# Second attention of a gated cross-attention kernel: the turning of the probabilities and their product with the values take later places in TensorE's slot

## The chip, the cores and the metric

The kernel runs on one core of a Trainium2 chip. A core has a matrix engine (TensorE; PE in the profile, its weight loads are PEld), VectorE (DVE), ScalarE (ACT), GpSimd (POOL) and SyncE (SP), which issues the transfers. Each engine works through its own instructions in program order, and the engines wait for each other on semaphores. The metric is the device time of one execution in microseconds.

## The reference

The model is four layers, each a cross attention and a feed-forward block, each added to x through a gate. All act on 64 sequences of 64 tokens with 128 features. The change lies in the attention of the second layer:

```python
def _L1_xattn_ref(q, kv, x_seqlens, Wq, Wk, Wv, Wo, q_norm_w, k_norm_w):
    DIM, HEADS, HEAD_DIM = (128, 16, 64)
    ...
    qh = rms_norm(qh, q_norm_w)          # qh = q @ Wq, per head
    kh = rms_norm(kh, k_norm_w)          # kh = kv @ Wk, per head
    mask = (jnp.arange(s, dtype=jnp.int32)[None, :] < x_seqlens[:, None])[:, None, None, :]
    scores = jnp.einsum('bhld,bhsd->bhls', qh, kh) * (1.0 / np.sqrt(HEAD_DIM))
    scores = jnp.where(mask, scores, NEG_INF)
    attn = jax.nn.softmax(scores, axis=-1)
    o = jnp.einsum('bhls,bhsd->bhld', attn, vh)
    o = o.transpose(0, 2, 1, 3).reshape(b, l, HEADS * HEAD_DIM)
    return o @ Wo
...
x = x + jnp.tanh(g_xattn[1]) * _L1_xattn_ref(_layernorm(x, axis=-1), ctx_1024, _lenS2, ...)
```

## The kernel before

The whole model is one program; its stages follow each other. The second attention is `l1_xattn`, from about 827 to 1311 us of the profiled span. Its work is cut into 64 slots. A slot is one tile of 128 tokens (two sequences) and eight of the sixteen heads, so two slots make a tile and four slots a pair of tiles. The value and output weights are multiplied into one matrix per head at the start, so that the projected values already have the output's 128 features.

The order on every engine is written out by hand, in a function `slot(g, j)` for each: `g` counts eight slots, `j` is the slot within them. The stage is pipelined over three slots. In slot s an engine does

- for n = s: the projections of queries and keys (`project_q` L1410, `project_k` L1416), their squares (ScalarE, L1549 and L1554), sums (VectorE, L1639 and L1644), the power -1/2 (GpSimd, L1351 and L1360) and the scaling (VectorE, `l1x_nm_q` L1649, `l1x_nm_k` L1655);
- for m = s - 1: the turning of the scaled queries and keys (`turn_q` L1434, `turn_k` L1442) and the copies out (ScalarE, L1559 and L1565), the mask and the scores (`mask_scores` L1452, `scores` L1465), the projection of the values in two halves, one per sequence (`project_v(…, 0)` and `project_v(…, 1)`, both L1423, copied out by `copy_v`, L1572), the maximum, the subtraction and the exponential (L1665, L1670 and on ScalarE `exp` L1579);
- for p = s - 2: the sums and reciprocals (VectorE, L1675 and L1678), the scaling of the probabilities (GpSimd, L1364), their turning (`turn_probs` L1474), the copy out (ScalarE, `copy_pT` L1584) and the product with the values (`values` L1490).

Some slots have more. Below, slot 0, 1, 2 or 3 is the slot's number modulo four. In slot 0 TensorE also turns the normalised x of an earlier pair (L250). In slot 1 GpSimd copies the next pair of inputs between the two powers (L1341, L1342). In slot 2 VectorE adds a pair's result to x and measures it (L1683, L216, L225), between the reciprocals and the sums of squares, and GpSimd takes its power. In slot 3 VectorE applies the norm.

The queries and the probabilities are turned in the same PSUM bank, `turn0`; `turn_probs` therefore waits until the queries of this slot have been copied out, and `turn_q` of the next slot until the probabilities have been. `prob` and `probT` have one buffer each, `vo` has two. The next projection into `proj_q` waits for `l1x_nm_q` of the slot before, that into `proj_k` for `l1x_nm_k`.

Of the kernel before, what the change touches and what calls it, by code (L numbers as in the profile page):

```python
# [78 lines left out]
def count(n):  # L79

    return n + 1
# [1186 lines left out]
def l1_xattn(core, nc, d):  # L1268

    H, HD, U = 16, 64, 8  # L1270
# [5 lines left out]
    with ExitStack() as ctx:  # L1276
# [39 lines left out]
        def lagging(g, j, lag):  # L1316
            back, j = divmod(j - lag, U)
            return g + back, j

        def live(g):  # L1320
            return not isinstance(g, int) or 0 <= g < GROUPS
# [4 lines left out]
        with nc.Block() as block:  # L1326
# [66 lines left out]
            def _(pe):  # L1393
# [25 lines left out]
                def project_v(g, j, b):  # L1419
                    n, h, at = U * g + j, j % 2, j // 2 % 2 * P + b * SEQ  # L1420
                    after(pe, vo_ready, 2 * n + b)
                    for a in range(2):
                        ins = nc.tensor.matmul(proj_v[a * SEQ:(a + 1) * SEQ, :], cs[:, j // 4, at:at + SEQ], wvo[:, h, a, :],  # L1423
                                               start=True, stop=True)
                    ins.then_inc(v_done, 1)
# [43 lines left out]
                def turn_probs(n):  # L1469
                    pe.wait_ge(prob_ready, count(n + 1))  # L1470
                    pe.wait_ge(qT_ready, count(at_most(n + 2, U * GROUPS)))
                    after(pe, pT_ready, n)
                    for c in range(C):
                        ins = nc.tensor.transpose(turn0[:, c * P:(c + 1) * P],  # L1474
                                                  prob[:, 2 * c:2 * c + 2, :].rearrange("p a k -> p (a k)"),
                                                  core.const("ident"))
                    ins.then_inc(p_turned, 1)
# [17 lines left out]
                def slot(g, j):  # L1495
                    if live(g):
                        project_q(g, j)
                    h, i = lagging(g, j, 1)
                    if live(h):
                        turn_q(U * h + i)  # L1500
                    if live(g):
                        project_k(g, j)
                    if isinstance(g, int) and g == 0 and j == 0:
                        fold_weights()
                    h, i = lagging(g, j, 1)
                    if live(h):
                        turn_k(U * h + i)
                    h, i = lagging(g, j, 2)
                    if live(h):
                        turn_probs(U * h + i)  # L1510
                    if j % 4 == 0:
                        h, i = lagging(g, j, 8)
                        if live(h):
                            after(pe, ns.ready, 2 * h + i // 4)
                            norm_tensor(core, nc, pe, ns, 2 * h + i // 4, norm_bank, 2)
                    h, i = lagging(g, j, 1)
                    if live(h):
                        mask_scores(h, i)
                        project_v(h, i, 0)
                        scores(h, i)  # L1520
                    h, i = lagging(g, j, 2)
                    if live(h):
                        values(h, i)
                    h, i = lagging(g, j, 1)
                    if live(h):
                        project_v(h, i, 1)

                for g in range(2):
                    for j in range(U):
# [9 lines left out]
            def _(act):  # L1539
# [41 lines left out]
                def copy_pT(n):  # L1581
                    act.wait_ge(p_turned, count(n + 1))
                    after(act, pv_done, n)
                    nc.scalar.activation(probT[:, :, :], turn0[:, :].rearrange("p (c q) -> p c q", c=C), ACT.Copy)\  # L1584
                        .then_inc(pT_ready, 1)

                def slot(g, j):
                    if live(g):
                        square_q(U * g + j)
                    h, i = lagging(g, j, 1)  # L1590
                    if live(h):
                        copy_qT(U * h + i)
                    if live(g):
                        square_k(U * g + j)
                    if isinstance(g, int) and g == 0 and j == 0:
                        copy_folded()
                    h, i = lagging(g, j, 1)
                    if live(h):
                        copy_kT(U * h + i)
                    h, i = lagging(g, j, 2)  # L1600
                    if live(h):
                        copy_pT(U * h + i)
                    if j % 4 == 0:
                        h, i = lagging(g, j, 8)
                        if live(h):
                            norm_scalar(core, nc, act, ns, 2 * h + i // 4, norm_bank, 2)
                    h, i = lagging(g, j, 1)
                    if live(h):
                        copy_v(h, i, 0)
                        exp(U * h + i)  # L1610
                        copy_v(h, i, 1)

                for g in range(2):
                    for j in range(U):
# [1631 lines left out]
```

## Time and profile before

| | us |
|---|---|
| median of three runs (2171.03 to 2174.78) | 2173.85 |
| the profiled execution | 2175.49 |
| its span, from the first to the last instruction | 2173.69 |
| TensorE busy in the span | 1925.7 |
| VectorE busy | 1558.8 |
| ScalarE busy | 821.0 |
| GpSimd busy | 729.3 |

In the profile a time is counted from the start of the span. TensorE's instructions overlap: the next starts while the last still drains, so a step's cost is the distance from its start to the next step's start, and not its duration. A weight load that is not hidden behind the work ahead starts at the same time as its multiplication and makes that step longer. "128\*64" beside an instruction is the part of the array that it uses: rows times columns. A bracket at a row's end is the engine's idle time before it and what ended it.

### The profile page before, as it was taken

The numbers are of one execution on the slowest core, as the hardware profiler recorded it, in microseconds if no ns is written. First come the engines' busy times: TensorE is split into PE (matmuls) and PEld (weight loads), VectorE is DVE, ScalarE is ACT, GpSimd is POOL, SyncE is SP. The second block draws the span as 40 slices with busy tenths as digits, with TensorE's granted clock in tenths as the row PEclk, the third lists the DMA queues.
The fourth block names the chain that finished last, engine by engine and source line by source line (L and its number), as shares of the span: only waits on it lengthen the run. The fifth ranks groups of instructions, "written<-read, shape, count | busy, mean of one in ns | idle before, by whom it ended". The sixth has DMA issues, their size and how long they took to land. (4 is left out here: it accounts for less than half of the span.)

```text
span 2173.7 us, 41664 instructions
## 1 busy us (share of the span) xinstructions
PE 1925.7 (89%) x14275; PEld 1026.0 (47%) x14275; DVE 1558.8 (72%) x3191; ACT 821.0 (38%) x1491; POOL 729.3 (34%) x967
## 2 busy tenths in 40 slices
PE   4659998998998987999999998969997999979965
PEld 2544444444444444555555554436663444436631
DVE  4767868878877865777777775756774666658978
ACT  3632012012012014666666663315652222225645
POOL 4551112112112105676666764454730000022301
PEclk8559999999999999999999998989998999999976
DMA  4302122122132141000000000000002533311001
GB/s 112 137 29 60 43 57 59 36 61 59 33 65 59 30 107 65 2 2 1 0 0 0 0 2 1 1 8 14 14 6 74 129 88 96 91 33 19 15 1 39
DMA packets 60079, 89.66 MB, mean 41 GB/s; under 512 B 23720, under 2 KB 42024, under 8 KB 55472
## 3 DMA queue, kind: packets, MB, share of 16 engines
q1 hardware_dynamic: 59952, 88.04, 16.5%
q8 instruction: 71, 1.16, 0.2%
q14 instruction: 56, 0.46, 0.1%
HBM read 80.85 MB, written 2.97 MB: 39 GB/s over the span
## 5 line engine op out<-in xcount | busy, mean ns | idle before, releaser
L916 POOL TENSOR_TENSOR l0f_v<-l0f_val,l0f_top 64x256 f32<-64x256 f32 x128 | 78.2, 611 | 488.4 <-DVE l0f_val L1191 479.9
L1021 PE MATMUL l0f_acc<-l0f_z,w_all 128*128 128x512 f32 x512 | 228.8, 609 | 15.0 <-DVE l0f_z L1229 15.0
L970 PE MATMUL l0f_work<-w_all,l0f_xs 128*128 128x512 f32 x384 | 183.5, 600 | 15.3 <-DVE l0f_val L1186 14.6
L241 POOL TENSOR_SCALAR var_eps<-mean_var 128x4 f32<-128x4 f32 (+1 forms) x64 | 14.6, 228 | 462.7 <-DVE mean_var L225 460.8
L1021 PEld LDWEIGHTS l0f_acc<-l0f_z,w_all 128*128 128x128 f32 x512 | 99.1, 195 | 144.0 <-issue 123.9
L1423 PE MATMUL l1x_proj_v<-l1x_wvo,l1x_cs 128*64 128x512 f32 x512 | 134.9, 605 | 0.1
L1191 DVE COPY_PREDICATED l0f_val<-l0f_oh,l0f_work 128x512 f32<-128x512 int32 x160 | 116.8, 730 | 23.7 <-PE l0f_work L970 7.5
L2828 DVE TENSOR_TENSOR l2f_hu<-l2f_act_g,l2f_pu 128x512 f32<-128x512 f32 x104 | 71.2, 684 | 66.8 <-ACT l2f_act_g L2754 65.4
L2754 ACT ACTIVATE l2f_act_g<-l2f_pg 128x512 f32<-128x512 f32 x104 | 61.5, 594 | 149.4 <-PE l2f_pu L2695 141.5
L2703 PE MATMUL l2f_acc<-l2f_hid,w_all 128*128 128x512 f32 x208 | 107.4, 598 | 10.3 <-DVE l2f_hid L2834 10.3
L2694 PE MATMUL l2f_pg<-xnT_all,w_all 128*128 128x512 f32 x208 | 108.7, 605 | 0.0
L1229 DVE TENSOR_TENSOR l0f_z<-l0f_oT,l0f_first_mask 128x512 f32<-128x512 f32 x128 | 87.2, 691 | 29.1 <-PE l0f_acc L1021 22.8
L2430 ACT ACTIVATE a_probT<-a_pT 128x512 f32<-128x512 f32 x128 | 76.3, 596 | 83.6 <-PE a_pT L2315 83.5
L970 PEld LDWEIGHTS l0f_work<-w_all,l0f_xs 128*128 128x128 f32 x384 | 66.1, 189 | 88.2 <-issue 31.3
L2695 PE MATMUL l2f_pu<-xnT_all,w_all 128*128 128x512 f32 x208 | 107.1, 596 | 0.0
L1351 POOL TENSOR_TENSOR l1x_rs_q<-l1x_ms_q,minus_half 128x8 f32<-128x8 f32 x64 | 104.8, 1637 | 5.7 <-POOL l1x_ms_q L1347 0.8
L1360 POOL TENSOR_TENSOR l1x_rs_k<-l1x_ms_k,minus_half 128x8 f32<-128x8 f32 x64 | 104.8, 1637 | 5.3
L1229 DVE TENSOR_TENSOR l0f_z<-l0f_oT,w_all 128x512 f32<-128x512 f32 x128 | 88.6, 692 | 21.2 <-PE l0f_acc L1021 20.8
L1364 POOL TENSOR_TENSOR l1x_prob<-l1x_prob,l1x_inv 128x512 f32<-128x512 f32 x64 | 66.7, 1043 | 101.5 <-DVE l1x_inv L1678 101.5
L2516 DVE TENSOR_REDUCE a_mx<-a_score 128x16 f32<-128x1024 f32 x64 | 77.6, 1213 | 28.6 <-PE a_score L2301 27.6
L1649 DVE TENSOR_TENSOR l1x_nm_q<-l1x_proj_q,l1x_rs_q 128x512 f32<-128x512 f32 x64 | 44.3, 692 | 70.7 <-POOL l1x_rs_q L1351 70.7
L1141 ACT ACTIVATE xn<-l0f_acc 128x512 f32<-128x512 f32 x8 | 4.8, 597 | 238.2 <-PE l0f_acc L1021 238.2
(389 smaller groups left out, 4418.6 us busy)
## 6 DMA issues: line engine op xcount, KB each, us to landing
l0f_first_mask<-onehots SPq DMA_DIRECT2D x32, 512.0 KB, 5.8
w_all<-onehots SPq DMA_DIRECT2D x32, 512.0 KB, 11.8
w_all<-combination SPq DMA_DIRECT2D x40, 256.0 KB, 5.0
w_all<-in_weights SPq DMA_DIRECT2D x1, 4640.0 KB, 16.7
l0x_m_b<-running_max SPq DMA_DIRECT2D x16, 256.0 KB, 4.5
w_all<-combination SPq DMA_DIRECT2D x16, 224.0 KB, 4.5
w_all<-combination SPq DMA_DIRECT2D x16, 192.0 KB, 4.1
w_all<-combination SPq DMA_DIRECT2D x16, 160.0 KB, 4.1
```

The lines of the kernel that those rows point to most:

```text
L916: nc.gpsimd.tensor_tensor(v2[a * SEQ:(a + 1) * SEQ, t % 2, b, :, :], val[r, t % 2, :, :].rearrange("p (c a) k -> p c a k", a=2)[:, :, a, : ...
L970: nc.tensor.matmul(value_banks[e % 3][:, :], xs[:, t * P:(t + 1) * P], ve[:, e, :], start=True, stop=True).then_inc(ve_done, 1)
L1021: nc.tensor.matmul(acc[:, :], oe[:, n % E, n // E, :], z[:, n % Z, :], start=(n == 0), stop=(n == C * E - 1)).then_inc(acc_done, 1)
L1191: nc.vector.copy_predicated(val[:, t % 2, :, :], m_e, w3).then_inc(pick_done, 1)
L1229: nc.vector.tensor_tensor(z[:, n % Z, :], oT[:, n // E, :], masks[n // E][:, n % E, :], ALU.mult)\
L1351: nc.gpsimd.tensor_tensor(rs_q[:, :], ms_q[:, 1, :], core.half[:, 0:HU], ALU.pow).then_inc(rs_q_done, 1)
L1360: nc.gpsimd.tensor_tensor(rs_k[:, :], ms_k[:, 1, :], core.half[:, 0:HU], ALU.pow).then_inc(rs_k_done, 1)
L1423: ins = nc.tensor.matmul(proj_v[a * SEQ:(a + 1) * SEQ, :], cs[:, j // 4, at:at + SEQ], wvo[:, h, a, :], start=True, stop=True)
L2516: nc.vector.tensor_reduce(mx[:, t % 2, :], score[t % 2][:, :].rearrange("p (h k) -> p h k", h=H), AX.X, ALU.max).then_inc(max_done, 1)
L2694: nc.tensor.matmul(pg[n % 3][:, :], wg[:, c * P:(c + 1) * P], x_of(g), start=True, stop=True)
L2695: nc.tensor.matmul(pu[n % 3][:, :], wu[:, c * P:(c + 1) * P], x_of(g), start=True, stop=True)\
L2703: nc.tensor.matmul(acc[:, :], wd[:, c * P:(c + 1) * P], hid[:, n % 3, :], start=(c == 0), stop=(c == CH - 1)).then_inc(acc_done, 1)
```

## The change

Nothing is added or removed. On TensorE, `turn_probs` of p leaves its place behind `turn_k` and stands behind `scores` of m; `values` of p, which stood between `scores` and the second half of `project_v`, stands behind that half, at the end of the slot. On ScalarE `copy_pT` leaves its place behind `copy_kT` and stands behind the first `copy_v`, and the second `copy_v` is ahead of `exp` and no longer behind it. The other engines keep their orders.

```diff
--- before.py
+++ after.py
@@ -1505,9 +1505,6 @@
                     h, i = lagging(g, j, 1)
                     if live(h):
                         turn_k(U * h + i)
-                    h, i = lagging(g, j, 2)
-                    if live(h):
-                        turn_probs(U * h + i)
                     if j % 4 == 0:
                         h, i = lagging(g, j, 8)
                         if live(h):
@@ -1520,10 +1517,13 @@
                         scores(h, i)
                     h, i = lagging(g, j, 2)
                     if live(h):
-                        values(h, i)
+                        turn_probs(U * h + i)
                     h, i = lagging(g, j, 1)
                     if live(h):
                         project_v(h, i, 1)
+                    h, i = lagging(g, j, 2)
+                    if live(h):
+                        values(h, i)
 
                 for g in range(2):
                     for j in range(U):
@@ -1597,9 +1597,6 @@
                     h, i = lagging(g, j, 1)
                     if live(h):
                         copy_kT(U * h + i)
-                    h, i = lagging(g, j, 2)
-                    if live(h):
-                        copy_pT(U * h + i)
                     if j % 4 == 0:
                         h, i = lagging(g, j, 8)
                         if live(h):
@@ -1607,8 +1604,13 @@
                     h, i = lagging(g, j, 1)
                     if live(h):
                         copy_v(h, i, 0)
+                    h, i = lagging(g, j, 2)
+                    if live(h):
+                        copy_pT(U * h + i)
+                    h, i = lagging(g, j, 1)
+                    if live(h):
+                        copy_v(h, i, 1)
                         exp(U * h + i)
-                        copy_v(h, i, 1)
 
                 for g in range(2):
                     for j in range(U):
```

TensorE in the running part of the stage, from the projection of the keys of one slot to that of the next; `l1x_turn` is the bank that is turned into, `l1x_y` the product with the values. Before:

```order
L1416 MATMUL l1x_proj_k<-w_all,l1x_cs 128x512
L1442 MATMUL l1x_turn<-consts,l1x_nm_k 128x128 x4
L1474 MATMUL l1x_turn<-consts,l1x_prob 128x128 x4
L1452 MATMUL l1x_score<-l1x_mask,ident_bf 128x256 x2
L1423 MATMUL l1x_proj_v<-l1x_wvo,l1x_cs 64x512 x2
L1465 MATMUL l1x_score<-l1x_kT,l1x_qT 64x64 x16
L1490 MATMUL l1x_y<-l1x_vo,l1x_probT 64x128 x8
L1423 MATMUL l1x_proj_v<-l1x_wvo,l1x_cs 64x512 x2
L1410 MATMUL l1x_proj_q<-w_all,l1x_xs 128x512
L1434 MATMUL l1x_turn<-consts,l1x_nm_q 128x128 x4
L1416 MATMUL l1x_proj_k<-w_all,l1x_cs 128x512
```

and with the change:

```order
L1416 MATMUL l1x_proj_k<-w_all,l1x_cs 128x512
L1442 MATMUL l1x_turn<-consts,l1x_nm_k 128x128 x4
L1452 MATMUL l1x_score<-l1x_mask,ident_bf 128x256 x2
L1423 MATMUL l1x_proj_v<-l1x_wvo,l1x_cs 64x512 x2
L1465 MATMUL l1x_score<-l1x_kT,l1x_qT 64x64 x16
L1474 MATMUL l1x_turn<-consts,l1x_prob 128x128 x4
L1423 MATMUL l1x_proj_v<-l1x_wvo,l1x_cs 64x512 x2
L1490 MATMUL l1x_y<-l1x_vo,l1x_probT 64x128 x8
L1410 MATMUL l1x_proj_q<-w_all,l1x_xs 128x512
L1434 MATMUL l1x_turn<-consts,l1x_nm_q 128x128 x4
```

The four turns of `l1x_prob` went from behind the key turns to behind the scores, and the second pair of `l1x_proj_v` from behind `l1x_y` to ahead of it.

ScalarE in the same part, from the copy of the turned keys of one slot to that of the next. Before:

```order
L1565 ACTIVATE l1x_kT<-l1x_turn,cols 128x512
L1584 ACTIVATE l1x_probT<-l1x_turn 128x512
L1572 ACTIVATE l1x_vo<-l1x_proj_v 128x512
L1579 ACTIVATE l1x_prob<-l1x_diff 128x512
L1572 ACTIVATE l1x_vo<-l1x_proj_v 128x512
L1549 ACTIVATE l1x_sq_q<-l1x_proj_q 128x512
L1559 ACTIVATE l1x_qT<-l1x_turn,cols 128x512
L1554 ACTIVATE l1x_sq_k<-l1x_proj_k 128x512
```

and with the change:

```order
L1565 ACTIVATE l1x_kT<-l1x_turn,cols 128x512
L1572 ACTIVATE l1x_vo<-l1x_proj_v 128x512
L1584 ACTIVATE l1x_probT<-l1x_turn 128x512
L1572 ACTIVATE l1x_vo<-l1x_proj_v 128x512
L1579 ACTIVATE l1x_prob<-l1x_diff 128x512
L1549 ACTIVATE l1x_sq_q<-l1x_proj_q 128x512
L1559 ACTIVATE l1x_qT<-l1x_turn,cols 128x512
L1554 ACTIVATE l1x_sq_k<-l1x_proj_k 128x512
```

The copy into `l1x_probT` went from ahead of both value copies to between them, and the exponential, `l1x_prob`, from between them to behind both.

## Rows read from the trace of the kernel before

**Rows 1.** Windows over the stage: busy time of each engine, granted clock, DMA.

```profile
core 0: us, PE busy (x) PEld busy (x) DVE busy (x) ACT busy (x) POOL busy (x), PEclk, DMA share, GB/s
...
1000.00:1060.00 60.00, 58.56 (x634) 33.28 (x626) 43.68 (x80) 37.33 (x67) 41.83 (x50) 1.00 0.00 0
```

**Rows 2.** Waits from 850 to 1300 us: total, times, longest.

```profile
PE l1x_turn L1474 <- POOL l1x_prob L1364: 11.4, 30, 1.4
```

**Rows 3.** TensorE timeline, slot 1 of four: start, duration, instruction.

```profile
979.82 1.13 PE L1410 MATMUL l1x_proj_q<-w_all,l1x_xs 128*128 128x512 f32 x2
980.78 0.60 PE L1434 MATMUL l1x_turn<-consts,l1x_nm_q 128*128 128x128 f32 x4
981.22 1.02 PE L1416 MATMUL l1x_proj_k<-w_all,l1x_cs 128*128 128x512 f32 x2
982.08 0.60 PE L1442 MATMUL l1x_turn<-consts,l1x_nm_k 128*128 128x128 f32 x4
982.52 0.60 PE L1474 MATMUL l1x_turn<-consts,l1x_prob 128*128 128x128 f32 x4
982.96 0.38 PE L1452 MATMUL l1x_score<-l1x_mask,ident_bf 128*128 x2
983.27 1.08 PE L1423 MATMUL l1x_proj_v<-l1x_wvo,l1x_cs 128*64 128x512 f32 x4
984.27 0.69 PE L1465 MATMUL l1x_score<-l1x_kT,l1x_qT 64*64 64x64 f32 x32
984.90 1.09 PE L1490 MATMUL l1x_y<-l1x_vo,l1x_probT 128*64 128x128 f32 x16
985.83 1.03 PE L1423 MATMUL l1x_proj_v<-l1x_wvo,l1x_cs 128*64 128x512 f32 x4
986.78 1.13 PE L1410 MATMUL l1x_proj_q<-w_all,l1x_xs 128*128 128x512 f32 x2
```

**Rows 4.** TensorE timeline, slots 2 and 3, from the same view.

```profile
989.84 0.66 PE L1474 MATMUL l1x_turn<-consts,l1x_prob 128*128 128x128 f32 x4 [0.19 <-POOL l1x_prob L1364]
...
994.15 1.12 PE L1410 MATMUL l1x_proj_q<-w_all,l1x_xs 128*128 128x512 f32 x2
...
995.75 1.13 PE L1416 MATMUL l1x_proj_k<-w_all,l1x_cs 128*128 128x512 f32 x2
...
997.82 0.66 PE L1474 MATMUL l1x_turn<-consts,l1x_prob 128*128 128x128 f32 x4 [0.50 <-POOL l1x_prob L1364]
998.31 0.38 PE L1452 MATMUL l1x_score<-l1x_mask,ident_bf 128*128 x2
...
1002.14 1.12 PE L1410 MATMUL l1x_proj_q<-w_all,l1x_xs 128*128 128x512 f32 x2
```

**Rows 5.** TensorE timeline, slot 0 of the same four slots.

```profile
972.64 1.13 PE L1410 MATMUL l1x_proj_q<-w_all,l1x_xs 128*128 128x512 f32 x2
...
975.77 0.38 PE L250 MATMUL l1x_y<-consts,xn 128*128 128x128 f32 x2
975.99 0.38 PE L1452 MATMUL l1x_score<-l1x_mask,ident_bf 128*128 x2
```

**Rows 6.** ScalarE timeline, squares of slot 1, copy of turned probabilities in slot 3.

```profile
980.98 0.60 ACT L1549 ACTIVATE l1x_sq_q<-l1x_proj_q 128x512 f32<-128x512 f32 x1 [0.34 <-PE l1x_proj_q L1410]
...
998.51 0.60 ACT L1584 ACTIVATE l1x_probT<-l1x_turn 128x512 f32<-128x512 f32 x1 [0.21 <-PE l1x_turn L1474]
```

**Rows 7.** VectorE timeline, the key normalisation that slot 3 waits for.

```profile
995.01 0.69 DVE L1655 TENSOR_TENSOR l1x_nm_k<-l1x_proj_k,l1x_rs_k 128x512 f32<-128x512 f32 x1
```

**Rows 8.** TensorE timeline, the last slots of the stage.

```profile
1296.62 0.60 PE L1442 MATMUL l1x_turn<-consts,l1x_nm_k 128*128 128x128 f32 x4
1298.59 0.65 PE L1474 MATMUL l1x_turn<-consts,l1x_prob 128*128 128x128 f32 x4 [1.38 <-POOL l1x_prob L1364]
...
1300.62 0.69 PE L1465 MATMUL l1x_score<-l1x_kT,l1x_qT 64*64 64x64 f32 x32
```

**Rows 9.** ScalarE timeline, the last exponential of the stage.

```profile
1302.83 0.63 ACT L1579 ACTIVATE l1x_prob<-l1x_diff 128x512 f32<-128x512 f32 x1 [1.50 <-DVE l1x_diff L1670]
```

## The prediction

> **What bounds the kernel now.** I first read the busy time by stretches over the stage that is changed. TensorE is busy for 58.56 of 60 us, at a granted clock of 1.00, and every other engine for 44 us or less [rows 1]. So the stage goes by what TensorE does and by the little that it waits. The waits say for what: for GpSimd's scaled probabilities, ahead of their turning, in 30 of some 60 slots [rows 2]. The timeline of TensorE then shows a pattern that repeats every four slots. By the starts of the query projections the slots take 979.82 - 972.64 = 7.18 us (slot 0), 6.96 (slot 1), 994.15 - 986.78 = 7.37 (slot 2) and 1002.14 - 994.15 = 7.99 (slot 3) [rows 3 to 5]: 29.50 in all. Slot 1 has no wait in it [rows 3]; slot 0 is the same and 0.22 for two more turns, 975.77 to 975.99 [rows 5].
>
> What the waits cost is read against slot 1. There the probabilities' turning starts 0.44 behind that of the keys, 982.52 - 982.08. Slot 2 is 0.41 longer than slot 1, and the one wait in it is ahead of that turning, at 989.84. Slot 3 has two. The key projection starts at 995.75, 1.60 behind the query projection and not 981.22 - 979.82 = 1.40, and it then lasts 0.11 longer since its weights weren't loaded beforehand [rows 3, 4]. The turning starts at 997.82, 2.07 behind the key projection, where slot 1 has 1.30 and the 0.11 would make 1.41: that is 0.66, and 0.05 more since its own first load is bare.
>
> The second question is what TensorE would wait for if those waits were gone. The key projection of slot 3 starts just as VectorE ends the scaled keys, 995.01 + 0.69 = 995.70 [rows 4, 7]. That scaling ends a chain on the other engines which begins with the query projection of slot 1: squares (980.98, [rows 6]), sum, power, the copy of inputs on GpSimd, the second power, then in slot 2 the addition to x, which lies only in that slot, sums, power, query scaling, maximum, subtraction, key scaling. From the query projection of slot 1 to the key projection of slot 3 that is 995.75 - 979.82 = 15.93 us, and none of its links is a step that the change moves.
>
> **The change, part by part.** *The wait for the scaled probabilities* goes. The turning now stands behind the mask (0.31, 982.96 to 983.27), the first values (1.00) and the scores (0.63) [rows 3]. So in slot 3 it comes 1.94 later against its slot than before, where it was at most 0.66 late. I take that wait to be nothing in all slots.
>
> *The passages between shapes of the array* cost something new. In a slot before, TensorE goes from 128 rows by 128 columns to 128 by 64 (values), to 64 by 64 (scores), to 128 by 64 (product, values) and back: four passages. Now the turning, 128 by 128, lies between scores and values: five. Rows show what a passage takes. Two turns followed by the same shape take 0.22 [rows 5]; the two mask steps, of 128 columns each in the array, take 0.31 ahead of the 128 by 64 values: 0.09 more on leaving. The values take 1.00 when entered behind another shape and 0.95 behind the product, which has theirs: 0.05 more on entering [rows 3]. With the change the turning is entered behind another shape (+0.05, since behind its wait in slot 3 it takes 998.31 - 997.82 = 0.49 and not 0.44 [rows 4]) and left for another (+0.09), the second values are entered so (+0.05), and the product no longer is (-0.05, taken equal to what the values show). That is x = 0.14 us in every slot. Its bounds: nothing, if the scores' own 0.63 already holds the cost of a passage and TensorE merely trades one for another; and 0.30, if each of the two new entries costs the 0.11 that the query projection's bare load does and the leaving 0.09. I take 0.14, since it comes from the nearest rows.
>
> The Trainium skill (TensorEngine Tiling (Array Packing), Key Properties) has this as a rule: changing the tiling mode drains TensorE. It gives no price. It speaks against this change; if it didn't hold x would be 0 and the sum below about 4.5 us lower. By this rule, the mask's 0.31 against the turns' 0.22 agrees.
>
> *The product now waits for a younger copy.* Before, `copy_pT` had some 2 us until the product; now it has the second values alone. From the turning's start: 0.66 until it ends, 0.03 until the copy starts (998.48 to 998.51 [rows 4, 6]), 0.60 for the copy, about 0.05 back, as between the key scaling's end and its projection: 1.34. TensorE gets to the product after the turning, 0.49 + 0.09, and the values, 0.95 - 0.09 + 0.05: 1.49. The copy is in time by 0.15 us. It costs nothing, but its cover is thin, and that lifts x's lower end: with x = 0 the product would wait 0.05.
>
> *ScalarE's order.* `copy_pT` stands behind the first value copy, which it needs not wait for, since that copy is done when the turning starts: the values end before the scores, which take 0.63. The exponential stands behind the second value copy. In slot 1, on the times of before, the second values would start at 979.82 + 5.23 = 985.05 (the steps above added up), last 1.1 and be copied by 986.7, some 0.2 behind the end of the subtraction: a delay of 0.2. VectorE meanwhile scales the keys for 0.69 [rows 7], so at most 0.2 reaches the sums, and these have the 1.3 us of slack that the turning gained. Squares of queries now come right behind the exponential and not behind a copy as well. Cost: nothing on the path.
>
> *The sum.* Per four slots: slot 0 takes 7.18 + x. Slots 1 and 2 and the start of slot 3 take the larger of TensorE's own 2 · (6.96 + x) + 1.40 = 15.32 + 2x and the chain's 15.93: the chain, up to x = 0.30. So the wait that slot 2 loses is not won; it becomes a longer wait of the key projection in slot 3. From there to the next query projection it is 1002.14 - 995.75 = 6.39 now, less 0.66 and 0.05, plus x: 5.68 + x. In all 28.79 + 2x against 29.50: **-0.71 + 2x**, at x = 0.14 -0.43. Times 16 groups of four: -6.9 us.
>
> *The end of the stage.* The last but one turning waits 1.38 with the last scores queued behind it [rows 8]. Now the scores don't stand behind it: 1296.62 + 0.44, + 0.22 (norm), + 0.31, + 1.01 (values) = 1298.60 in place of 1300.62. Of these 2.0 us the exponential keeps less, as it stands behind the second values: these start at 1298.60 + 0.63 + 0.58 = 1299.8, last 1.1, and are copied by 1301.5, where it started at 1302.83 [rows 9]. Nothing then stands between it and the last product: -1.3 us, with ends at -2.0 and -0.6.
>
> Total -8.2 us. The span of 2173.69 becomes 2165.5, the profiled 2175.49 becomes 2167.3. The median of before is 1.64 under its profiled execution; from the median, 2173.85 - 8.2 = **2165.6 us**, -0.38%.
>
> **The rivals.** (a) *The passages eat most of it.* x lies between 0.23 and 0.34, by the longer bare loads: 2168.6 to 2173.3. At 0.30 the sum is -0.11 · 16 - 1.3 = -3.1: 2170.8, within 0.2%. For it: the query projection's 0.11. Against: turning shows 0.05 for the same thing.
>
> (b) *Slower.* Above x = 0.30 TensorE's own work bounds all four slots, and each slot pays in full: the change is -0.11 + 4 · (x - 0.30) per four, even with before, the end's 1.3 us included, at x = 0.35. The place is the end of the slot, turning, second values, product: if the copy of the turned probabilities is late by more than the 0.15 of cover, the product, with 16 loads in its row, starts bare in every slot. At x = 0.45 it is (-0.11 + 0.60) · 16 - 1.3 = +6.5: 2180.4. Against it: the 1.34 and 1.49 above, each from rows.
>
> (c) *The chain gives way.* If the chain's 15.93 is partly slack that came from the order on ScalarE (the squares behind a copy), the key projection's wait goes too, and TensorE's own slots are all: 4 · 6.96 + 0.22 + 4x = 28.62, -0.88 · 16 - 1.3 = -15.4: 2158.5. Against it: ScalarE's squares in slot 1 start as soon as the projection ends [rows 3, 6].
>
> (d) *Little new cost.* x near 0.05: -0.61 · 16 - 1.3 = -11.1, 2162.8. It is the lower part of the forecast and counted with it.
>
> **How the numbers follow.** A measurement here can tell about 0.2%, 4.3 us, from no change. The forecast, x from 0.05 to 0.23, gives 2162.8 to 2168.6: 0.60. Rival (c) 0.09, rival (a) 0.20, rival (b) 0.11. Faster by over 0.2% are the forecast, (c) and a little of (a), which begins at 2168.6: 0.71. Within 0.2%: most of (a) and the near part of (b), 0.20. Slower: 0.09. The range goes from 2159.5, inside (c) with the lower bound x = 0 (-0.71 · 16 - 2.0 = -13.4, 2160.5) in it, to 2172.5, which holds (a) but for its last 0.8 us.
>
> **What would show it.** In the trace after: no idle time ahead of the turning of `l1x_prob` outside the last slots; slots of about 7.3, 7.1, 7.1 and 7.4 to 7.5; the distance from the query projection of slot 1 to the key projection of slot 3 still 15.9; the distance from turning to second values 0.58 and from the values to the product about 0.9; the product's start not bound by the copy. I am wrong if TensorE idles before the product (the cover failed), if turning to values takes over 0.7 (x mis-sized), or if the 15.9 has moved (the chain was none). Should TensorE's granted clock fall within the stage from the 1.00 (of 2.4 GHz) that it has in [rows 1], the sum doesn't hold at all.

## The result and the profile after

The changed kernel takes 2168.56 us (median of 20 runs, 2164.36 to 2173.02) against 2174.39 us of the kernel before in the same comparison (20 runs, 2167.27 to 2178.1). The ratio is 0.9978, with a 95% interval of 0.9970 to 0.9986: 4.8 us faster (3.0 to 6.5). Measured once more, beside other kernels, it is 0.9970 (0.9958 to 0.9982), 6.5 us. The prediction was 8.2 us faster, 2165.6 us.

The profiled execution took 2164.36 us, with a span of 2162.6 us, 11.1 less than before. Not all of that is the stage. From the start of the first product of the weights (827.9 us before, 822.9 after) to the start of the last product with the values the stage takes 480.9 us before and 474.3 us after: **6.6 us less**. The 5.0 us less ahead of the stage and the 0.5 us more behind it belong to stages that the change doesn't touch; more on them in the last section.

First the busy time over the stretch that [rows 1] shows (busy time and, in brackets, instructions of each engine, then granted clock and transfers):

```profile
core 0: us, PE busy (x) PEld busy (x) DVE busy (x) ACT busy (x) POOL busy (x), PEclk, DMA share, GB/s
1000.00:1060.00 60.00, 59.87 (x613) 33.09 (x613) 44.35 (x81) 39.08 (x68) 42.46 (x50) 1.00 0.00 0
```

TensorE is now busy for 59.87 of 60 us, where it was 58.56. The idle time that this view shows went; it doesn't show a wait that is shorter than the overlap of two steps, such as the 0.2 us ahead of slot 3's key projection. The granted clock stayed at 1.00. What weight loads still wait for, from 850 to 1290 us (total, times, longest); a weight load that waits is not yet a multiplication that waits:

```profile
PEld l1x_y L1490 <- issue: 27.2, 40, 0.8
...
PEld l1x_y L1490 <- ACT l1x_probT L1584: 11.2, 20, 0.6
...
PEld l1x_proj_k L1416 <- DVE l1x_nm_k L1657: 3.1, 10, 0.3
```

No turning of probabilities waits for GpSimd in this stretch; only the stage's last one does, for 2.42 us, at 1293.89. In its place the loads of the product (`l1x_y`) wait for the copy of the turned probabilities, and for "issue", which means that no event of another engine explains it. The key projection of slot 3 waits as it did: it starts 1.63 us behind the query projection in the median of the loop's groups, 1.61 before, where a slot without a wait has 1.40.

TensorE's timeline of the new order (start, duration, instruction), with slot 1 from 973.05, slot 2 from 980.16, slot 3 from 987.39 and slot 0 from 994.79:

```profile
973.05 1.12 PE L1410 MATMUL l1x_proj_q<-w_all,l1x_xs 128*128 128x512 f32 x2
...
980.16 1.13 PE L1410 MATMUL l1x_proj_q<-w_all,l1x_xs 128*128 128x512 f32 x2
...
982.86 0.38 PE L1452 MATMUL l1x_score<-l1x_mask,ident_bf 128*128 x2
983.17 1.08 PE L1423 MATMUL l1x_proj_v<-l1x_wvo,l1x_cs 128*64 128x512 f32 x4
...
984.81 0.66 PE L1474 MATMUL l1x_turn<-consts,l1x_prob 128*128 128x128 f32 x4
985.39 1.08 PE L1423 MATMUL l1x_proj_v<-l1x_wvo,l1x_cs 128*64 128x512 f32 x4
986.36 1.09 PE L1490 MATMUL l1x_y<-l1x_vo,l1x_probT 128*64 128x128 f32 x16
987.39 1.13 PE L1410 MATMUL l1x_proj_q<-w_all,l1x_xs 128*128 128x512 f32 x2
...
988.97 1.13 PE L1416 MATMUL l1x_proj_k<-w_all,l1x_cs 128*128 128x512 f32 x2
...
992.32 0.66 PE L1474 MATMUL l1x_turn<-consts,l1x_prob 128*128 128x128 f32 x4
992.90 1.08 PE L1423 MATMUL l1x_proj_v<-l1x_wvo,l1x_cs 128*64 128x512 f32 x4
993.81 1.04 PE L1490 MATMUL l1x_y<-l1x_vo,l1x_probT 128*64 128x128 f32 x16
994.79 1.13 PE L1410 MATMUL l1x_proj_q<-w_all,l1x_xs 128*128 128x512 f32 x2
...
1000.23 1.08 PE L1423 MATMUL l1x_proj_v<-l1x_wvo,l1x_cs 128*64 128x512 f32 x4
1001.18 1.09 PE L1490 MATMUL l1x_y<-l1x_vo,l1x_probT 128*64 128x128 f32 x16
1002.21 1.12 PE L1410 MATMUL l1x_proj_q<-w_all,l1x_xs 128*128 128x512 f32 x2
```

and ScalarE's copies of the turned probabilities in slots 2 and 3:

```profile
985.50 0.60 ACT L1584 ACTIVATE l1x_probT<-l1x_turn 128x512 f32<-128x512 f32 x1 [0.61 <-PE l1x_turn L1474]
...
993.01 0.60 ACT L1584 ACTIVATE l1x_probT<-l1x_turn 128x512 f32<-128x512 f32 x1 [0.60 <-PE l1x_turn L1474]
```

The lengths of all slots, by the starts of the query projections, in the running part of the stage (slots 16 to 55 of 64, median of each kind, and the sum as a mean of ten groups):

| us | slot 0 | slot 1 | slot 2 | slot 3 | four slots | stage |
|---|---|---|---|---|---|---|
| before | 7.18 | 6.97 | 7.37 | 7.99 | 29.51 | 480.9 |
| after | 7.42 | 7.11 | 7.19 | 7.45 | 29.16 | 474.3 |
| predicted | 7.32 | 7.10 | 7.10 | 7.55 | 29.07 | |

### The profile page after: what moved, and what is told of

Same layout as the page of the kernel before. It is cut to its first block and busy times, and to the rows that moved or that the text cites. A ratio compares the mean times of both kernels' runs of the same rounds, so it can differ in the third digit from the quotient of the medians.

```text
span 2162.6 us, 41664 instructions
## 1 busy us (share of the span) xinstructions
PE 1926.3 (89%) x14275; PEld 1025.8 (47%) x14275; DVE 1558.3 (72%) x3191; ACT 830.1 (38%) x1491; POOL 728.8 (34%) x967
## 5 line engine op out<-in xcount | busy, mean ns | idle before, releaser
L916 POOL TENSOR_TENSOR l0f_v<-l0f_val,l0f_top 64x256 f32<-64x256 f32 x128 | 78.2, 611 | 485.2 <-DVE l0f_val L1191 476.6
L1572 ACT ACTIVATE l1x_vo<-l1x_proj_v 128x512 f32<-128x512 f32 x128 | 76.4, 597 | 61.3 <-PE l1x_proj_v L1423 61.3
```

The lines of the kernel that those rows point to most:

```text
L916: nc.gpsimd.tensor_tensor(v2[a * SEQ:(a + 1) * SEQ, t % 2, b, :, :], val[r, t % 2, :, :].rearrange("p (c a) k -> p c a k", a=2)[:, :, a, : ...
```

## Experiments

The open points were four: whether the chain over the other engines really takes back what slot 2 gains; whether the 0.14 us is the passages between shapes; why slots 0 and 2 are 0.1 us longer than predicted though the copy is in time; and what the reordering on ScalarE is worth. Slots and stage of every kernel that was run:

| | slot 0 | slot 1 | slot 2 | slot 3 | four slots | stage | ratio to before (95%) |
|---|---|---|---|---|---|---|---|
| before | 7.18 | 6.97 | 7.37 | 7.99 | 29.51 | 480.9 | |
| after | 7.42 | 7.11 | 7.19 | 7.45 | 29.16 | 474.3 | 0.9978 (0.9970 to 0.9986) |
| copy's wait last | 7.33 | 7.11 | 7.11 | 7.53 | 29.09 | 473.3 | 0.9962 (0.9949 to 0.9975) |
| exponential first | 7.42 | 7.11 | 7.19 | 7.45 | 29.16 | 472.5 | 0.9962 (0.9948 to 0.9975) |
| after, inputs behind power | 7.42 | 7.11 | 7.18 | 7.11 | 28.82 | 469.3 | 0.9927 (0.9914 to 0.9941) |
| before, inputs behind power | 7.18 | 6.97 | 6.96 | 7.82 | 28.93 | 471.3 | 0.9966 (0.9952 to 0.9980) |
| turning behind the mask | 7.18 | 6.96 | 7.15 | 7.99 | 29.28 | 476.6 | 0.9992 (0.9983 to 1.0001) |
| product back | 8.28 | 7.94 | 8.04 | 7.94 | 32.21 | 522.5 | a single execution, 2215.97 us |
| older probabilities | 7.87 | 7.18 | 7.00 | 6.97 | 29.01 | 471.4 | 0.9965 (0.9953 to 0.9977) |
| the same, inputs behind power | 7.40 | 7.18 | 6.96 | 6.96 | 28.47 | 463.3 | 0.9931 (0.9918 to 0.9945) |
| copy's wait last, inputs behind power | 7.33 | 7.11 | 7.11 | 7.12 | 28.67 | 467.1 | 0.9926 (0.9907 to 0.9945) |
| after, again | 7.42 | 7.11 | 7.19 | 7.47 | 29.18 | 474.6 | 0.9970 (0.9958 to 0.9982) |

The slots of the changed kernel repeat to 0.02 us and its stage to 0.3 us in two profiles, while whole times scatter by several us. The reasons are therefore judged by slots and stage.

**The product's waits.** In `values` of the changed kernel:

```diff
-                    pe.wait_ge(pT_ready, count(n + 1))
                     pe.wait_ge(vo_ready, count(2 * n + 2))
                     if j % 4 == 0:
                         after(pe, res_done, 2 * g + j // 4)
                     if j % 4 == 2:
                         after(pe, ns.ready, 2 * g + j // 4)
+                    pe.wait_ge(pT_ready, count(n + 1))
```

> The changed kernel; on TensorE the product's wait for the copy of the turned probabilities is the last of its two or three waits and no longer the first. In the trace of the changed kernel the product starts 0.95 to 0.97 us behind the second values in slots 0 and 2 (three waits) and 0.91 in slots 1 and 3 (two waits), though the copy ends at the same place in all. Theory: the copy is met late, at 1.29 of 1.49 us, and the waits behind it in TensorE's queue are then handled one after the other, about 0.05 to 0.1 us each; with the copy's wait last slot 0 falls from 7.42 to 7.32, slot 2 from its 7.2 to 7.1 (which slot 3 takes back by the chain), four slots from 29.16 to about 29.07, the stage by 1 us. Rival: the copy's data themselves are too late, or ScalarE's write and TensorE's load disturb each other: then slots 0 and 2 stay at 0.95 to 0.97.

Slot 0 fell to 7.33, slot 2 to 7.11, and four slots to 29.09. TensorE's and ScalarE's rows of slot 0:

```profile
999.86 0.66 PE L1474 MATMUL l1x_turn<-consts,l1x_prob 128*128 128x128 f32 x4
1000.44 1.08 PE L1423 MATMUL l1x_proj_v<-l1x_wvo,l1x_cs 128*64 128x512 f32 x4
1001.35 1.04 PE L1490 MATMUL l1x_y<-l1x_vo,l1x_probT 128*64 128x128 f32 x16
```

```profile
1000.55 0.60 ACT L1584 ACTIVATE l1x_probT<-l1x_turn 128x512 f32<-128x512 f32 x1 [0.60 <-PE l1x_turn L1474]
```

The copy starts 0.69 behind the turning here too (1000.55 - 999.86), as in the changed kernel (985.50 - 984.81, 993.01 - 992.32), and the product now starts 0.91 behind the second values (1000.44 to 1001.35) and lasts 1.04, where slot 0 of the changed kernel shows 0.95 (1000.23 to 1001.18) and 1.09. Only the waits' order differs. So the lateness was not the data's: the waits that stand behind one that is met late take time of their own after it. The rival, a disturbance between the copy and the load, falls. What slot 2 gained, 7.19 to 7.11, slot 3 lost to the chain, 7.45 to 7.53.

**ScalarE's order.** The exponential ahead of the second value copy again:

```diff
-                        copy_v(h, i, 1)
                         exp(U * h + i)
+                        copy_v(h, i, 1)
```

> The changed kernel with the exponential ahead of the second value copy on ScalarE again, the one part of ScalarE's new order that TensorE's doesn't ask for. Theory (this part is worth nothing): four slots stay within 0.1 us of 29.16, the chain from the query projection of slot 1 to the key projection of slot 3 stays at 15.9; at the stage's end about 0.7 us less, since the last exponential doesn't stand behind a copy. Rival (ScalarE's order carries part of the gain, since the copy holds the squares of the next queries back): four slots 0.3 us or more longer, the stage 5 us longer.

The four slots stayed at 29.16 and the stage is 1.8 us shorter than with the change. The end of the stage says why. Last exponential, changed kernel and this one:

```profile
1291.14 0.62 ACT L1579 ACTIVATE l1x_prob<-l1x_diff 128x512 f32<-128x512 f32 x1
```

```profile
1294.95 0.63 ACT L1579 ACTIVATE l1x_prob<-l1x_diff 128x512 f32<-128x512 f32 x1 [0.30 <-DVE l1x_diff L1672]
```

It starts 1291.14 - 1278.45 = 12.69 us behind the last query projection in the changed kernel, and 1294.95 - 1283.04 = 11.91 here: 0.8 of the 1.8. The rest is the clock. Last turning and last product of the changed kernel, and of this one:

```profile
1293.89 1.11 PE L1474 MATMUL l1x_turn<-consts,l1x_prob 128*128 128x128 f32 x4 [2.42 <-POOL l1x_prob L1364]
1295.69 1.97 PE L1490 MATMUL l1x_y<-l1x_vo,l1x_probT 128*64 128x128 f32 x16 [0.69 <-ACT l1x_probT L1584]
```

```profile
1297.71 0.66 PE L1474 MATMUL l1x_turn<-consts,l1x_prob 128*128 128x128 f32 x4 [1.81 <-POOL l1x_prob L1364]
1299.05 1.09 PE L1490 MATMUL l1x_y<-l1x_vo,l1x_probT 128*64 128x128 f32 x16 [0.69 <-ACT l1x_probT L1584]
```

The same 16 loads and multiplications take 1.97 and 1.09. The granted clock from 1294 to 1298 us is 0.50 (1.2 GHz) in the changed kernel, and 1.00 here from 1298 to 1300; in the kernel before it is 0.68 from 1304 to 1309, and its last product takes 1.97 too. Ahead of the last turning TensorE had been idle for 2.42 us in the changed kernel and for 1.81 here. From turning to product it is 1.80 us against 1.34, and from its first to its last multiplication's start the product takes 0.7 us more: the other 1.0 and more. So a stage's length has some 1.2 us in it that go by the clock at its end, and the theory holds: this part of the change is worth nothing in the running slots and costs 0.8 us at the end.

**The chain over the other engines.** On GpSimd, the copies of the next inputs behind the second power:

```diff
-                        if j % 4 == 1 and (not isinstance(g, int) or 2 * g + j // 4 + 1 < 2 * GROUPS):
-                            stage(2 * g + j // 4 + 1, (j // 4 + 1) % 2)
                         inverse_k(U * g + j)
+                        if j % 4 == 1 and (not isinstance(g, int) or 2 * g + j // 4 + 1 < 2 * GROUPS):
+                            stage(2 * g + j // 4 + 1, (j // 4 + 1) % 2)
```

> The changed kernel with one more edit on GpSimd: the copies of the next pair of inputs stand behind the second power of slot 1 and not between the two powers. Theory (the chain of 15.92 us over the other engines sets the start of the key projection of slot 3 and takes back what slot 2 gained): the chain loses the two copies, some 0.75 us, and falls under TensorE's own 15.6; the wait of 0.2 ahead of the key projection and its bare load of 0.1 go, slot 3 falls from 7.44 to 7.1 to 7.2, four slots from 29.16 to about 28.85, the stage by 4 to 5 us against the changed kernel, 11 to 12 against the kernel before. Rival (the wait in slot 3 has another cause, VectorE's load by itself): slot 3 keeps 7.4, no difference to the changed kernel.

> The kernel before with that GpSimd edit alone. Theory: the copies also delay the key scaling, the exponential's sums and so the probabilities of slot 2: its turning no longer waits (7.37 to 6.96), slot 3 keeps most of its wait since the addition to x lies in slot 2 (7.99 to about 7.87), four slots from 29.50 to about 28.95, the stage 8 us shorter: as much as the change itself gives or more, without a fifth passage. Rival: the turning's wait is VectorE's and not GpSimd's, and nothing moves.

Both came out as the chain has it. With the change, slot 3 fell from 7.45 to 7.11 and four slots to 28.82; TensorE's projections (query of slots 1, 2 and 3, key of slot 3, query of slot 0) and GpSimd's second power, copies and next scaling of probabilities:

```profile
975.37 1.13 PE L1410 MATMUL l1x_proj_q<-w_all,l1x_xs 128*128 128x512 f32 x2
...
982.48 1.12 PE L1410 MATMUL l1x_proj_q<-w_all,l1x_xs 128*128 128x512 f32 x2
...
989.67 1.12 PE L1410 MATMUL l1x_proj_q<-w_all,l1x_xs 128*128 128x512 f32 x2
...
991.07 1.02 PE L1416 MATMUL l1x_proj_k<-w_all,l1x_cs 128*128 128x512 f32 x2
...
996.78 1.12 PE L1410 MATMUL l1x_proj_q<-w_all,l1x_xs 128*128 128x512 f32 x2
```

```profile
980.32 1.64 POOL L1360 TENSOR_TENSOR l1x_rs_k<-l1x_ms_k,minus_half 128x8 f32<-128x8 f32 x1
981.91 0.40 POOL L1341 COPY l1x_xs<-xnT_all 128x256 f32 x1
982.25 0.40 POOL L1342 COPY l1x_cs<-ctxT_all 128x256 f32 x1
983.88 1.04 POOL L1364 TENSOR_TENSOR l1x_prob<-l1x_prob,l1x_inv 128x512 f32<-128x512 f32 x1 [1.23 <-DVE l1x_inv L1680]
```

From the query projection of slot 1 to the key projection of slot 3 it is 991.07 - 975.37 = 15.70 us, which is TensorE's own work; in the kernel before and in the changed one it is 15.93 and 15.92 in the slots shown (median 15.94 and 15.93 of ten). The key projection has no wait and no bare load. The copies lie where GpSimd waited anyway. In the kernel before, the same edit alone takes the wait out of slot 2 (6.96) and leaves most of slot 3's (7.82): 29.51 to 28.93. That is a larger gain per four slots, 0.58, than the change's 0.35.

**The passages between shapes.** The kernel before, with the turning behind the mask only:

```diff
-                    h, i = lagging(g, j, 2)
-                    if live(h):
-                        turn_probs(U * h + i)
...
                         mask_scores(h, i)
+                    hp, ip = lagging(g, j, 2)
+                    if live(hp):
+                        turn_probs(U * hp + ip)
+                    if live(h):
                         project_v(h, i, 0)
```

> The kernel before with the probabilities' turning behind the two mask steps and nothing else moved. All of these are 128 by 128, so TensorE still makes four passages between shapes and not five, and the turning stands 0.31 us later. Theory (a slot costs 0.14 more for a fifth passage only): slots 0 and 1 stay at 7.18 and 6.96, slot 2 falls from 7.37 to about 7.16 and slot 3 keeps 7.99 or loses up to 0.3; four slots 29.0 to 29.3, the stage 3 to 8 us shorter than before. Rival (the 0.14 is the turning's new place, not the passage): slots 0 and 1 rise to 7.1 and 7.3 here too.

Its TensorE rows, from slot 1's query projection to slot 2's, and the mask and turning of slot 3:

```profile
973.73 1.12 PE L1410 MATMUL l1x_proj_q<-w_all,l1x_xs 128*128 128x512 f32 x2
...
976.42 0.38 PE L1452 MATMUL l1x_score<-l1x_mask,ident_bf 128*128 x2
976.64 0.60 PE L1474 MATMUL l1x_turn<-consts,l1x_prob 128*128 128x128 f32 x4
...
980.69 1.12 PE L1410 MATMUL l1x_proj_q<-w_all,l1x_xs 128*128 128x512 f32 x2
...
991.05 0.38 PE L1452 MATMUL l1x_score<-l1x_mask,ident_bf 128*128 x2
991.71 0.66 PE L1474 MATMUL l1x_turn<-consts,l1x_prob 128*128 128x128 f32 x4 [0.28 <-POOL l1x_prob L1364]
```

Slot 1 takes 6.96, as before. The turning (976.64) starts 0.22 behind the mask, with no passage between, and half of slot 2's wait is gone (7.37 to 7.15). Slots 0 and 1 carry no 0.14. In the changed kernel, where the turning stands between scores and values, it takes 0.58 to the next step (984.81 to 985.39) and not 0.44, and slot 1 is 0.14 longer. The rival, a cost of the later place, falls, as far as a place 0.31 us later can tell for one 1.94 us later. This kernel also shows the chain taking back: its distance stays 15.93, and what slot 2 gained is a longer wait of slot 3's key projection, which starts 1.82 us behind the query projection in the median and not 1.61. The expected sum was 29.0 to 29.3, and 29.28 came. In whole times no difference to the kernel before can be told.

**The product between turning and values.** The changed kernel with `values` ahead of `project_v(h, i, 1)` again:

```diff
-                        project_v(h, i, 1)
                         values(h, i)
+                        project_v(h, i, 1)
```

> The changed kernel with the product ahead of the second values again, as before, but behind the turning. Theory: the product then has no work between itself and the turning that it depends on, and waits out end of turning, copy and way back, 0.66 + 0.03 + 0.60 + 0.05 = 1.34 less 0.6: 0.75 us in each slot; slots of 7.8 to 8.1, the stage about 35 us longer than before. It tells how thin the cover is that the second values give. Rival: TensorE's cost is set elsewhere and the slots stay under 7.4.

Turning and product of slot 0 in the unrolled part ahead of the loop, and of slots 0 and 1 in the loop:

```profile
892.81 0.66 PE L1474 MATMUL l1x_turn<-consts,l1x_prob 128*128 128x128 f32 x4
894.15 1.09 PE L1490 MATMUL l1x_y<-l1x_vo,l1x_probT 128*64 128x128 f32 x16 [0.69 <-ACT l1x_probT L1584]
...
988.40 0.66 PE L1474 MATMUL l1x_turn<-consts,l1x_prob 128*128 128x128 f32 x4
989.93 1.09 PE L1490 MATMUL l1x_y<-l1x_vo,l1x_probT 128*64 128x128 f32 x16 [0.88 <-ACT l1x_probT L1584]
...
996.46 0.66 PE L1474 MATMUL l1x_turn<-consts,l1x_prob 128*128 128x128 f32 x4
997.88 1.09 PE L1490 MATMUL l1x_y<-l1x_vo,l1x_probT 128*64 128x128 f32 x16 [0.76 <-ACT l1x_probT L1584]
```

In slot 1 the product starts 1.42 us behind the turning, with 0.76 idle ahead of it: 0.84 more than the 0.58 that the turning itself takes with its passage. The way from turning to product stands bare here, and it depends on the waits behind the copy's. It is 1.34 in every slot of the unrolled part, as worked out in the prediction; in the loop it is 1.42 in slots 1 and 3, with one more wait, and 1.53 and 1.52 in slots 0 and 2, with two. The slots are 7.9 to 8.3, the stage 41.6 us longer than before, some more than the 35 expected. So the second part of the change is what makes the first one possible, and the cover it gives is one step thick.

**Probabilities of one slot earlier.** The kernel before with turning and product at their old places, but for slot s - 3 (two buffers of `prob`, four of `vo`, the addition to x and its norm a slot later):

```diff
-                    h, i = lagging(g, j, 2)
+                    h, i = lagging(g, j, 3)
                     if live(h):
-                        turn_probs(U * h + i)
+                        turn_probs(U * h + i, i % 2)
...
-                    h, i = lagging(g, j, 2)
+                    h, i = lagging(g, j, 3)
                     if live(h):
                         values(h, i)
```

> The kernel before with the turning and the product one slot later instead (probabilities of slot s - 3, two buffers of prob and four of vo, the addition to x and its norm one slot later too), each at its old place within the slot. Four passages, and no wait for scaled probabilities. Theory: x = 0 with all the turning's waits gone, so slots of 7.0 and 7.2 but for the one behind the addition to x; four slots 28.7 by the chain of the other engines, the stage 11 to 15 us shorter than before, twice what the change gives. Rival (the passages cost nothing and the gain is set by the other engines alone): four slots 29.1 as with the change.

> The kernel with the older probabilities and the copies of the inputs behind the second power as well. Theory: the chain is shorter by 0.75 us, so that TensorE's own 28.06 or the other engines' loop over probabilities, powers and subtraction (about 6.84 a slot, with the addition some 28.4 in four) bounds: four slots 28.1 to 28.5, the stage 16 to 22 us shorter than before. Rival: VectorE is the bound at 28.7 and the copies are hidden.

With the inputs' copies moved as well, three of four slots are TensorE's bare work; query projections of slots 1, 2, 3 (the slot numbers are those of the kernel before, whose slot 0 norm now lies in slot 1):

```profile
975.08 1.13 PE L1410 MATMUL l1x_proj_q<-w_all,l1x_xs 128*128 128x512 f32 x2
...
982.26 1.12 PE L1410 MATMUL l1x_proj_q<-w_all,l1x_xs 128*128 128x512 f32 x2
...
989.22 1.12 PE L1410 MATMUL l1x_proj_q<-w_all,l1x_xs 128*128 128x512 f32 x2
```

7.18 and 6.96: four passages and no wait, 28.47 in four slots (28.1 to 28.5 expected) and a stage 17.6 us shorter than before, the shortest of all. Without the copies moved it is 29.01, above the 28.7 that was expected: slot 0, behind the addition, takes 7.87, with its key projection waiting for the scaled keys. The copies are on this chain too, since moving them takes slot 0 to 7.40; by how much it grows with the new places I had under-estimated. So with the probabilities' waits and the fifth passage both away, TensorE's own four slots would be 4 · 6.96 + 0.22 = 28.06, 1.45 less than before, and the chain holds 0.95 of that back.

**Both small edits on the change.** Copy's wait last and inputs behind the power, and the changed kernel again:

> The changed kernel with both small edits: the copy's wait last in the product, and the input copies behind the second power. Theory: the two add up, since the chain no longer takes back what TensorE saves in slots 1 and 2: from 28.82 us in four slots less 0.09 in slot 0 and 0.08 in slot 2 to 28.65, the stage 13 us shorter than before. Rival (the waits' order only ever moved the idle time to slot 3): 28.8 as without it. The time of the whole kernel is not expected to follow the stage to better than some 5 us, since the stretches of 1.2 GHz after the stage fell differently in each kernel.

> The changed kernel once more, for its stage and for what lies around it on this chip beside the others. Theory: the stage is again 29.16 us in four slots and 6 to 8 us shorter than before in all, and the rest of the kernel, which the change doesn't touch, differs by up to 5 us from the first profile of the same kernel, as the clock is granted. Rival (the change alters the rest, by where the stage ends): the rest is the same as in its first profile, within 1 us.

28.67, as expected (28.65): the waits' order gives 0.15 once the chain is out of the way (28.82 to 28.67), where alone it gave 0.07. The stage is 13.8 us shorter than before, and the time 0.9926 of it. The changed kernel again gave 29.18 and 474.6.

## Why the prediction was right, point by point

**The number** was right by a hair. 2168.56 us lies 0.04 under the upper end of the forecast, 2168.6, where the rival of costlier passages begins. Against the kernel measured beside it the gain is 4.8 us, and that end stands for 5.3. The rest of the kernel scatters by several us, so that the time could as well have fallen among that rival's. What bears the prediction out is the slots and the stage, 6.6 us shorter.

**The wait for the probabilities** went in all slots but the last, as said.

**The passages** were sized rightly. x was to be 0.14: slot 1 went from 6.97 to 7.11. The turning entered and left for another shape was to take 0.49 + 0.09 = 0.58, and takes 0.58 (984.81 to 985.39). The second values were to take 0.91, and take 0.91 in slot 3 (992.90 to 993.81). The Trainium skill (TensorEngine Tiling (Array Packing), Key Properties) says that a change of tiling mode drains TensorE. The traces agree that a change costs time: the mask steps take 0.22 ahead of the turning, which has their shape (976.42 to 976.64), and 0.31 ahead of the values, which have another (982.86 to 983.17). What TensorE does in the 0.09 between no run shows.

**The chain** was the right bound: 988.97 - 973.05 = 15.92 after, 15.93 before. But it took back little. The wait that slot 2 lost was 0.40; the fifth passage in slots 1 and 2 used up 0.3 of it and the product's waits 0.07 in slot 2, and only 0.02 became a longer wait of slot 3's key projection (1.61 to 1.63), where 0.13 was forecast. The chain's price was there before the change; the kernel with inputs behind power shows that it is 0.34 in four slots. From there to the next query projection 5.68 + x = 5.82 was said, and 994.79 - 988.97 = 5.82 came.

**The copy's cover** is the step that failed. "The copy is in time by 0.15 us. It costs nothing": its data are in time, 986.10 in slot 2 against values that would leave TensorE at 986.30. But the product has three waits in slots 0 and 2 and two in the others, the copy's first, and the ones behind it were to be costed too. The way of 1.34 from turning to product holds in the unrolled part only; with the product back it is 1.42 in the loop's slots 1 and 3 and 1.53 and 1.52 in slots 0 and 2, against the 1.50 that turning and values take (0.59 and 0.91 in the medians). So the cover holds in slots 1 and 3, and by 0.02 to 0.04 it doesn't in slots 0 and 2: the product starts 0.95 and 0.93 behind the values (medians; 0.97 in the slot 2 shown) and not 0.91, and its first load is bare, 0.05 more. That is 0.09 in slot 0 and 0.07 in slot 2, of which the chain hides slot 2's, and makes four slots 29.16 and not 29.07.

**Sixteen groups** was too many. I read one group and took it for all. The first eight slots fill the pipeline. In slots 8 to 15 and 56 to 59, the part of the program whose waits are for constants, slot 3 is 7.73 before and not 7.99, and the gain is 29.25 - 28.82 = 0.43 a group; in the ten groups of the loop it is 0.35; and slots 60 to 62 have no inputs left to copy and no wait to lose, so that each only pays its passage, 0.45 in all (7.18, 6.96, 6.96 before, 7.33, 7.11, 7.11 after). Three times 0.43 and ten times 0.35 less 0.45 are 4.3, which is what the distance from slot 8 to slot 63 lost: 403.93 to 399.62. I had 6.9 for all slots.

**The end** was to give 1.3 us. The last exponential stood 1302.83 - 1288.56 = 14.27 behind the last query projection and stands 12.69 behind it: 1.6, though some of that is the wait in slot 63. From the last query projection to the last product it is 1.5 less (20.28 to 18.79). The first eight slots gave 0.8. In all 4.3 + 1.5 + 0.8 = 6.6 in place of 8.2.

**Against the rivals.** Passages that eat most of it, x of 0.23 or more, didn't come, though slot 0 paid 0.24 with the waits. The slower case, the copy that comes too late, was near: it needed no more than two waits behind the copy's to come 0.02 to 0.04 late. A chain that gives way didn't come either.

## What to carry to other kernels

An idle stretch on the busiest engine is worth only what the next dependency leaves of it: measure the distance from an early instruction to the late one along the other engines (15.93 us here) before counting a wait as won, and look on that path for work that could stand elsewhere; moving two copies of 0.4 us shortened four slots by 0.58 us, the change by 0.35. Where a step is placed so that its input comes just in time, put the wait for that input last among its waits. Putting a matrix step between steps that use another part of the array cost 0.14 us a slot here, and a place among steps of its own shape cost none.

## What the runs showed that I had not expected

The rest of the kernel, which is the same in all of them, differs by more than the change gives. Ahead of the stage the profiled executions take 822.9 to 828.6 us, two profiles of the changed kernel 822.9 and 825.0. Behind it they take 860.1 (after, inputs behind power) to 867.5 us (after, again). The stretch from 1310 to 2150 us of two kernels, the changed one with inputs behind power first, older probabilities with the same second, shows it in the granted clock (the number ahead of the last two):

```profile
1310.00:2150.00 840.00, 745.69 (x4736) 392.13 (x4737) 605.59 (x1371) 345.51 (x571) 220.93 (x327) 0.93 0.16 40
```

```profile
1310.00:2150.00 840.00, 746.80 (x4717) 394.51 (x4718) 598.90 (x1360) 342.42 (x567) 216.28 (x327) 0.91 0.16 39
```

The second has the stage shorter by 6.0 us (463.3 and 469.3), and yet both take the same time, 2157.57 and 2157.51 us in the median of five (on two chips, which gave 2171.88 and 2173.37 to the kernel before): behind the stage its profile takes 866.3 us and the other's 860.1, at a mean granted clock of 0.91 against 0.93. After the stage TensorE's clock falls to 1.2 GHz for some stretches (a granted 0.50 from 1297 to 1303 us in the changed kernel, from 1302 to 1308 with the exponential first), and how much of the later work falls into them differs. Whether where the stage ends sets this, or chance, stays open; the second profile of the changed kernel, 867.5 behind the stage against 865.3, was expected to tell 1 us from 5 and came between. A gain of 0.2 to 0.3% in one stage is of the size of these differences, and the stage's own length in the trace is the better measure of it.

The second thing is the price of waits that are already met when TensorE gets to them behind a late one. With the product back, where nothing hides it, the product starts 0.05 us behind the copy's end in the unrolled part (892.81 + 1.29 = 894.10 to 894.15, the copy ending 1.29 behind the turning's start as in the loop), 0.13 in the loop with one more wait and 0.24 with two. In the changed kernel the cover hides the first of these and not the second, 7.42 in the loop's slot 0 against 7.33 in the unrolled part. In the unrolled part the waits are for constants and in the loop for numbers that are computed; that this is the cause no run shows.
